# Counting edges into spans of 16 nodes with two counts in one PSUM cell, and edge messages as two float32r parts

### Which function is being tuned?

```python
msg = h[src] * norm[:, None]                                   # GCN, twice
out = jax.ops.segment_sum(msg, dst, num_segments=n_nodes)
...
e = relu(_bn(edge_attr @ ee_w1 + ee_b1, ee_g1, ee_bb1)) @ ee_w2 + ee_b2   # edge_attr: 200000 x 16
agg_edge = jax.ops.segment_sum(e, dst, num_segments=N)
h = h + agg_edge
neigh = jax.ops.segment_sum(h[src], dst, num_segments=N)       # GIN
```

### What was edited?

A span now holds 16 nodes, so there are 391 spans and 1563 + 391 - 1 steps. To keep a span's cells within a bank, source blocks 0 to 24 and 25 to 48 share cells: an edge from the second half is counted as 256 and not as 1. `hot_key` has 25 x 16 = 400 columns and takes a second scalar, the edge's worth, in the same instruction. ScalarE takes one span at a time out of PSUM as uint16. The dense pass reads the two bytes of a cell as two sources, with a step of two bytes, in 8 pieces of 6 or 7 source blocks and 17 groups (136 chunks in a pass). The edge messages are split: ScalarE's Relu writes a float32r high part, in two halves, VectorE subtracts it from the product for a float32r low part, and TensorE sums both with a float32r one-hot block. Two index rows are loaded in the pass and no longer in the prelude; the prelude counts the edges of each half for a test at the end of the first pass.

```diff
-NARROW = 8
+NARROW = 16
-BLOCK = SRCS * NARROW
+PAIRS = -(-SRCS // 2)
+FIRST_HALF = PAIRS * P
+BLOCK = PAIRS * NARROW
-UNIT = 2
-UNITRING = 4
+UNIT = 1
+UNITRING = 8
-SLOT = NARROW * 64
+SLOT = BANK
-GWIN = 46
+GWIN = 23
+PIECES = ((0, 7), (7, 6), (13, 6), (19, 6), (25, 6), (31, 6), (37, 6), (43, 6))
...
+                    link(dve, v.tensor_scalar(half, high, float(PAIRS), None, ALU.is_ge))
+                    link(dve, v.scalar_tensor_tensor(pair.bitcast(F32), half, -float(PAIRS), high, ALU.mult, ALU.add))
+                    link(dve, v.tensor_scalar(worth_out, half, 255.0, 1.0, ALU.mult, ALU.add))
...
-        staged = sb("staged", [P, 2, STAGE, UNIT, BLOCK], U8, tail)
+        staged = sb("staged", [P, 2, STAGE, UNIT, BLOCK], U16, tail)
...
                                 last = v.tensor_scalar(hot_key[:, h, k, :], key_iota[:],
-                                                       key_steps[:, bass.ds(i * (2 * BATCH) + (h * BATCH + k), 1)], None,
-                                                       ALU.is_equal)
+                                                       key_steps[:, bass.ds(i * (2 * BATCH) + (h * BATCH + k), 1)],
+                                                       worth_steps[:, bass.ds(i * (2 * BATCH) + (h * BATCH + k), 1)],
+                                                       ALU.is_equal, ALU.mult)
...
-                onehot = sb(f"onehot{layer}", [P, 2, 2 * GROUP, EWIN], F32, tail)
-                edge_msg = sb(f"edge_msg{layer}", [P, GROUP, 2, DIM], F32, tail)
+                onehot = sb(f"onehot{layer}", [P, 2, 2 * GROUP, EWIN], F32R, tail)
+                edge_msg = sb(f"edge_msg{layer}", [P, 2, GROUP, 2, DIM], F32R, tail)
...
-                src = raw[:, g % 2].rearrange("p (u s n) -> p s u n", u=GWIN, s=SRCS)[:, pieces[k]]
-                return ring[:, n % CRING].rearrange("p s (u n) -> p s u n", u=GWIN), src
+                at, size = PIECES[k]
+                half = k // FIRST_PIECES
+                src = raw[:, g % 2].bitcast(U8).rearrange("p (u s n c) -> p c s u n", u=GWIN, s=PAIRS, c=2)[
+                    :, half, at - half * PAIRS:at - half * PAIRS + size]
+                return ring[:, n % CRING, 0:size].rearrange("p s (u n) -> p s u n", u=GWIN), src
...
-                                nc.scalar.activation(edge_msg[:].rearrange("p r c d -> p r (c d)"),
-                                                     banks[:, 2:6, 0:2 * DIM], ACT.Relu).then_inc(s_msg, 1)
+                                for h in range(2):
+                                    nc.scalar.activation(message(0, h), products(h), ACT.Relu).then_inc(s_msg, 1)
...
+                    def low_parts(e):
+                        for h in range(2):
+                            dve.wait_ge(s_msg, 2 * e + h + 1)
+                            v.scalar_tensor_tensor(message(1, h), products(h), 0.0, message(0, h), ALU.max,
+                                                   ALU.subtract).then_inc(s_rest, 1)
...
+                            if 0 <= n - 4 < EDGE_GROUPS:
+                                add_sums(n - 4)
+                            if 0 <= n - 3 < EDGE_GROUPS:
+                                low_parts(n - 3)
                             if 0 <= n - 2 < EDGE_GROUPS:
                                 make_onehot(n - 2)
-                            if 0 <= n - 4 < EDGE_GROUPS:
-                                add_sums(n - 4)
...
-                        for s in range(SPLIT):
+                        at, size = PIECES[k]
+                        for s in range(size):
...
-                        pe.wait_ge(s_msg, e + 1)
                         pe.wait_ge(s_hot, e + 1)
+                        pe.wait_ge(s_rest, 2 * e + 2)
...
                             for c in range(2):
-                                last = nc.tensor.matmul(bank[6 + e % 2][:, r * EWIN:(r + 1) * EWIN],
-                                                        edge_msg[:, r, c, :], onehot[:, e % 2, 2 * r + c, :],
-                                                        start=(c == 0), stop=(c == 1))
+                                for part in range(2):
+                                    last = nc.tensor.matmul(bank[6 + e % 2][:, r * EWIN:(r + 1) * EWIN],
+                                                            edge_msg[:, part, r, c, :], onehot[:, e % 2, 2 * r + c, :],
+                                                            start=(c == part == 0), stop=(c == part == 1))
...
-        FIRST_PART = CHUNKS_ALL - 1
+        FIRST_PART = CHUNKS_ALL - 18
```

More of the change, by code:

```diff
@@ L31 @@
 U8 = mybir.dt.uint8
+U16 = mybir.dt.uint16
 ALU = mybir.AluOpType
@@ L85 @@
 TBUFS = 2
-CHUNKS_ALL = GROUPS * -(-SRCS // SPLIT)
+PIECES = ((0, 7), (7, 6), (13, 6), (19, 6), (25, 6), (31, 6), (37, 6), (43, 6))
+FIRST_PIECES = 4
+CHUNKS_ALL = GROUPS * len(PIECES)
+assert sum(n for _, n in PIECES) == SRCS and PIECES[FIRST_PIECES][0] == PAIRS
 CHUNK = 500
@@ L142, in program @@
         x1_dram = dram("x1_dram", (NODES, DIM))
-        counts = dram("counts", (P, NARROWS * BLOCK), U8)
+        counts = dram("counts", (P, NARROWS * BLOCK), U16)
         def by_window(ap):
@@ L240, in program @@
         key_steps = sb("key_steps", [P, BSLOTS], F32, first)
+        worth_steps = sb("worth_steps", [P, BSLOTS], F32, first)
         prelude = ExitStack()
@@ L255, in program @@
         falls = acc[0:WINDOW, 2 * HROWS:3 * HROWS]
+        node_cells = nodes[:].rearrange("p w d -> p (w d)")
+        src_all, upper = node_cells[:, 0:HROWS].bitcast(I32), node_cells[:, HROWS:2 * HROWS]
         one_row = spare[0:1].rearrange("p w d -> p (w d)")
@@ L300, in _ @@
                 link(dve, v.memset(end_narrow[:, NTILES - 1:NTILES], float(BSTEPS - 1)))
-                dve.wait_ge(s_dst, 32)
+                dve.wait_ge(s_dst, 48)
                 link(dve, v.tensor_tensor(falls, dst_all, dst_next, ALU.is_gt))
+                link(dve, v.tensor_scalar(upper, src_all, float(FIRST_HALF), None, ALU.is_ge, ALU.add,
+                                          accum_out=col[0:WINDOW, 1:2]))
                 v.tensor_reduce(col[0:WINDOW, 0:1], falls, AX.X, ALU.add).then_inc(s_falls, 1)
@@ L306, in _ @@
                 v.tensor_scalar(flags[:, 0:1], bank[0][0:1, 0:1], 0.0, None, ALU.is_equal)
+                v.tensor_copy(halves[:, 1:2], bank[0][0:1, 1:2])
+                v.tensor_scalar(halves[:, 0:1], bank[0][0:1, 1:2], -1.0, float(EDGES), ALU.mult, ALU.add)
             @block.tensor
@@ L504, in _ @@
                 windows, limits, ends = col_int[0:CB, 1, :], limit_int[:], col_int[0:UB, 3, :]
-                link(dve, v.tensor_scalar(limits, windows[:, QUEUE - 1::QUEUE], UNIT.bit_length() - 1, None,
-                                          ALU.arith_shift_right))
-                v.tensor_scalar(limits, limits, 1.0, None, ALU.add).then_inc(s_wrow, 1)
+                link(dve, v.tensor_scalar(windows, windows, NARROWS - 1, None, ALU.min))
+                v.tensor_scalar(limits, windows[:, QUEUE - 1::QUEUE], 1.0, None, ALU.add).then_inc(s_wrow, 1)
+                dve.wait_ge(s_wrow, 1)
                 v.tensor_scalar(windows, windows, RINGWINS - 1, SLOT.bit_length() - 1, ALU.bitwise_and, ALU.logical_shift_left).then_inc(s_wrow, 1)
@@ L603, in program @@
         got_rows = got_rows.bitcast(I32)
-        made_rows, at = arena_part(at, (RB, 1, SUPER))
+        made_rows, at = arena_part(at, (RB, 1, SUPER + P))
         far_row, at = arena_part(at, (1, 1, SUPER))
-        bits_rows, at = arena_part(at, (1, 1, SUPER))
+        bits_rows, at = arena_part(at, (1, 1, SUPER + P))
         bits_rows = bits_rows.bitcast(I32)
@@ L635, in _ @@
                     if kind == "wide":
-                        v.tensor_scalar(made, whole_row, w_wide[:, j:j + 1], None, ALU.subtract).then_inc(s_made, 1)
+                        v.tensor_scalar(made[:, 0:SUPER], whole_row, w_wide[:, j:j + 1], None,
+                                        ALU.subtract).then_inc(s_made, 1)
                         continue
                     src, dst = whole_row[:, 0:P], whole_row[:, P:]
-                    low_out, key_out = made[:, 0:P], made[:, P:]
-                    low, high, outside = bits_rows[:, 0, 0, 0:P], bits_rows[:, 0, 0, P:], far_row[:, 0, 0, 0:P]
+                    low_out, key_out, worth_out = made[:, 0:P], made[:, P:SUPER], made[:, SUPER:]
+                    low, high, pair = (bits_rows[:, 0, 0, c * P:(c + 1) * P] for c in range(3))
+                    half, outside = far_row[:, 0, 0, 0:P], far_row[:, 0, 0, P:]
                     dve.wait_ge(s_made, n)
@@ L650, in _ @@
                     link(dve, v.scalar_tensor_tensor(key_out, key_out, -float(MIDDLE), outside, ALU.add, ALU.add))
-                    link(dve, v.scalar_tensor_tensor(key_out, high, float(NARROW), key_out, ALU.mult, ALU.add))
+                    link(dve, v.scalar_tensor_tensor(key_out, pair.bitcast(F32), float(NARROW), key_out, ALU.mult,
+                                                     ALU.add))
```

(75 more changed lines are left out.)

17 lines of the change are left out of this document (8 added, 9 removed).

### Where does the old version spend its time?

The page is one execution under the profiler, slowest core; times in us unless marked ns, Lnnn a source line. Parts: engine busy times, 40 slices in busy tenths (PEclk is TensorE's granted clock), DMA queues, the critical chain, the costliest instruction groups (busy, mean ns, idle before and its releaser), DMA issues. The chain is left out here.

```text
span 3119.0 us, 51498 instructions
## 1 busy us (share of the span) xinstructions
PE 2204.7 (71%) x15623; PEld 1873.4 (60%) x15625; DVE 1507.0 (48%) x4417; ACT 1739.4 (56%) x1656; POOL 175.4 (6%) x101
## 2 busy tenths in 40 slices
PE   3832266566655655799999992799999950499971
PEld 1421144444433333699999992699999940499951
DVE  5975499998888777233333335233333255100001
ACT  0001114567878878566666651566666730399971
POOL 1584000000000000000000000000000010000000
PEclk9975599999988878799999996799999985799995
DMA  3321100011111111422222301422222211433302
GB/s 107 132 71 53 54 10 26 38 44 51 51 57 57 51 57 57 144 74 103 75 74 74 104 12 37 145 77 101 74 74 85 90 42 41 142 149 149 135 15 82
DMA packets 134249, 234.92 MB, mean 75 GB/s; under 512 B 24300, under 2 KB 109907, under 8 KB 127539
## 3 DMA queue, kind: packets, MB, share of 16 engines
q1 hardware_dynamic: 126420, 222.69, 20.4%
q0 software_dynamic: 7648, 9.87, 1.1%
HBM read 177.13 MB, written 55.26 MB: 75 GB/s over the span
## 5 line engine op out<-in xcount | busy, mean ns | idle before, releaser
L1250 PE MATMUL bank<-ring,parts 128*128 128x368 f32 x4998 | 905.8, 337 | 92.6 <-ACT ring L1177 75.9
L1250 PEld LDWEIGHTS bank<-ring,parts 128*128 128x128 f32 x4998 | 836.3, 190 | 121.3 <-issue 95.1
L1006 PE MATMUL bank<-hot_key,hot_low 128*128 128x392 bf16 x2352 | 528.1, 375 | 343.2 <-ACT bank L959 251.2
L1006 PEld LDWEIGHTS bank<-hot_key,hot_low 128*128 128x128 bf16 x2352 | 334.9, 148 | 536.6 <-issue 510.6
L1025 DVE TENSOR_SCALAR hot_key<-key_iota,key_steps 128x392 bf16<-128x392 bf16 x2352 | 569.2, 316 | 0.0
L1177 ACT ACTIVATE ring<-raw 128x2576 fp32r<-128x2576 uint8 x238 | 554.2, 2350 | 10.8 <-DMA raw<-counts 9.6
L957 ACT ACTIVATE staged<-bank 128x784 uint8<-128x784 f32 x391 | 321.6, 822 | 309.8 <-PE bank L1006 309.5
L1190 DVE TENSOR_TENSOR onehot<-node_iota,dst_steps 128x512 f32<-128x512 f32 x220 | 152.3, 692 | 613.9 <-PE bank L1272 613.9
L1272 PEld LDWEIGHTS bank<-onehot,edge_msg 128*128 128x128 f32 x3520 | 426.0, 193 | 8.8 <-ACT edge_msg L1166 8.8
L1272 PE MATMUL bank<-onehot,edge_msg 128*128 128x64 f32 x3520 | 420.3, 273 | 8.2 <-ACT edge_msg L1166 8.2
L1166 ACT ACTIVATE edge_msg<-bank 128x1024 f32<-128x1024 f32 x220 | 225.7, 1026 | 357.0 <-PE bank L1260 357.0
(11 more groups left out here) (206 smaller groups left out, 1110.1 us busy)
## 6 DMA issues: line engine op xcount, KB each, us to landing
raw<-counts SPq DMA_DIRECT2D x51, 2254.0 KB, 8.2
counts<-staged SPq DMA_DIRECT2D x97, 392.0 KB
attr_ring<-in_attr_tiles SPq DMA_DIRECT2D x880, 16.0 KB, 1.7
feat<-in_edge_attr SPq DMA_DIRECT2D x20, 625.0 KB
table<-nodes SPq DMA_DIRECT2D x3, 3125.0 KB
table_sb<-table SPq DMA_DIRECT2D x18, 448.0 KB, 6.5
nodes<-in_x SPq DMA_DIRECT2D x1, 3125.0 KB
x_rows<-in_x SPq DMA_DIRECT2D x1, 3125.0 KB
```

Source lines behind the costliest of these rows:

```text
L1006: last = nc.tensor.matmul(flat_banks[:, bass.ds(at, BLOCK)], hot_low[:, h, :, k], hot_key[:, h, k, :], start=False, stop=False, skip_group ...
L1250: last = nc.tensor.matmul(bank[g % 2][:, 0:GCOLS], parts[:, k * SPLIT + s, part, :], ring[:, n % CRING, s, :], start=(k == s == part == 0) ...
```

### How long did it take before?

| | |
|---|---|
| median of 3 runs | 3117.32 us (3114.38 to 3124.91) |
| the profiled execution: own time, span | 3120.74 us, 3119.0 us |
| busy, share of the span: PE, PEld, VectorE, ScalarE | 71%, 60%, 48%, 56% |
| `staged<-bank` on ScalarE, 784 columns, x391 | mean 822 ns |
| `bank<-empty` on ScalarE, 784 columns, x391 | mean 830 ns |
| `edge_msg<-bank` on ScalarE, 1024 columns, x220 | mean 1026 ns |
| `ring<-raw` on ScalarE, 2576 columns, x357 in three passes | mean 2344 to 2350 ns |
| `hot_key` on VectorE, 392 columns, x2352 | mean 316 ns |
| `onehot` on VectorE, 512 columns of float32, x220 | mean 692 ns |

### What was expected?

The prediction took VectorE to bind the counting stage almost throughout and TensorE to be never idle in the first two passes. From 3117 us it took 195 (counting) and 40 (messages): 2882 us, range 2790 to 2985 us.

### Faster or slower?

New time over old: 1.0239, so slower.

The changed kernel takes 3191.16 us (median of 4 runs, 3189.76 to 3198.95) against 3116.56 us (3114.38 to 3124.91): a ratio of 1.0239, 95% interval 1.0214 to 1.0265. It is slower by about 75 us; 2882 us was forecast.

What follows compares the result with a forecast made beforehand.

Steps and rivals of the forecast that it cites:

- the two dense passes with edge messages: First two passes, TensorE never idle: 0 to 100 us saved over 220 groups by float32r messages, 40 us counted.
- the counting stage: Stage of 868 us before the change: forecast at about 670 us after it, 195 us saved.
- this longer way from the products over Relu and subtraction to the sums: Edge messages in the dense passes: the longer way gives back some 0.1 us a group.
- a float32r record: Message matmuls on TensorE: 90 to 118 ns each, against 118 ns before, as the weight load stays.
- The mechanism: Counting stage: VectorE binds almost throughout, about 1315 steps at 0.33 us and 195 units at 1.2 us.
- if the second scalar is free: `hot_key` in the counting stage: condition for 1968 steps at nearly the same cost, 0.33 us a step.
- The fall to the float32 price: `hot_key` with two scalars at 0.54 us: eight steps 5.0 us, counting stage 1230 us, whole about 3440 us.
- ScalarE's limit late in the stage: Late counting stage: ScalarE's take and clear, 1.86 us a unit before, about 1.2 us after the change.
- the dense products: Dense passes: as many products as before; ScalarE's 136 smaller chunks cost some 4 us a pass, hidden in two.
- the part up to the first `hot_key`: The prelude, before the counting stage: stays about the same.

### Why was the prediction wrong?

The change was forecast to save 235 us and costs 75. The main cause: the two dense passes with edge messages lost 193 us (102 and 90), where 40 us saved had been forecast; that more than eats the 131 us gained in the counting stage, where 195 had been forecast. Of the 309 us between forecast and result these are about 233 and 64. With the messages in one float32 part and the table pieces asked for first, and the counting part of the change kept, the kernel took 3012.6 us, 104 us less than before the change; so the loss lies in those two things in the passes, and nowhere else of that size.

1. The low parts of the messages: a term that was mis-sized. The split makes VectorE subtract the rounded message from the product before TensorE may sum. The prediction put this longer way from the products over Relu and subtraction to the sums at "some 0.1 us a group", 22 us for 220 groups. Without the low parts, and with as many float32r matmuls, the kernel took 3063.2 us, 128 us less. The wait itself is about as long as forecast: in one turn of the trace the sums begin 0.11 us after the subtraction ends, 2.26 us after the dense matmuls begin and not 2.11. What the prediction did not count is the clock. With the wait, TensorE's granted clock falls to its lower level (1.2 in place of 2.4 GHz) 22 times, for 3.4 us each, in the 555.4 us behind the first group of the first pass (mean 0.93); without the low parts it stays at 1.00, and as many matmuls pass in 503.5 us. Of the 52 us between them, an estimate gives 37 us to the clock (22 times 3.4 us at half speed) and leaves 14 us to the wait, 0.13 us in each of 109 turns. The first groups give 12 to 16 us more a pass. That float32r as such lowers the clock, which I took for the likelier cause after the result, is refuted by that run. That the wait is what lets the clock fall, and not something else that VectorE's subtraction does to TensorE while it reads PSUM, is the plain reading of the trace, but it is not shown: the run took away both together.

2. The order of the DMA queue, which the prediction put at nothing, as it did not look at it. The change moved the loads of the edge features' tiles into the loop of the table pieces (parts of the node features, which each pass reads in at its start). In that queue each load of a piece now stands behind a load of tiles that waits for TensorE's products of an earlier group; and those stand behind sums that wait for VectorE, which works on the pieces in order. So in the first group a table piece is asked for only when the last one has been used: ScalarE waited 49.7 us for them, and the first eight turns took 94.7 us and not 48.5. With the pieces asked for first again, ScalarE waited 3.7 us, and the kernel took 3122.9 us, 68 us less, 34 us in each pass. The other part of the first group's loss came with the message split: with the queue put back the eight turns took 58.8 us, and with float32 messages as well 47.6. The tiles cannot simply all go behind the pieces: the last piece waits for VectorE, which by then waits for the low parts of group 2, so that group's tiles have to go ahead of it.

3. The message sums themselves. The prediction expected 90 to 118 ns for a float32r record (one matmul as the profile lists it) against 118 ns before, and counted 40 us saved on the messages. They take 1.87 us for 16 without waits, 117 ns, against 1.89 us: nothing is saved. The split does as many weight loads as float32 did by itself, and 16 of them take 1.92 us, as long as the sums, so they set the pace here. The Trainium skill ("TensorE: Matmul & The Clock Gate", section "LDWEIGHTS (loading the stationary operand)") gives the time of a weight load by its columns alone, as columns / 1.2 ns, which makes an estimate of 107 ns for 128. The trace comes near to it here, with 117 ns a record at 64 moving columns of float32r and 118 ns of float32; the feature products' loads, also of 128 columns but of 17 rows, came at 34 ns each (16 in 0.54 us).

4. The counting stage. The mechanism was right: fewer steps, and VectorE as the limit. The term that failed was "if the second scalar is free". `hot_key` took 381 ns and not 316. With one scalar the stage took 663 us, where 670 us had been forecast, and with it 738.5 us, so the second scalar made the stage about 75 us longer. The fall to the float32 price, which the prediction named as the way to a slower kernel, did not come; multiplying by a constant cost nothing (316 ns). It is the second read of a value from SBUF; whether the value's place, which the loop works out anew for each step, has a part in it was not tried. ScalarE's limit late in the stage is in part hidden by the slower `hot_key` and not removed: with one scalar TensorE waited 23 of 80 us there for ScalarE's clearing, and VectorE stood idle for 49 us of the stage in place of 11. That is why 64 ns for each of 1968 instructions come to 75 us and not to more.

5. The rest held, nearly: the dense products and the third pass hardly moved (287.0 to 288.1 us), and the part up to the first `hot_key`, which was to stay the same, grew by 9 us.

### What carries over to other kernels?

Where a stage keeps TensorE busy all the time at full clock, price a new producer in a turn by more than the wait it adds: here 0.13 us a turn cost three to four times that once the clock fell, while a producer that ended 0.88 us ahead of its consumer cost nothing. Look at the slack on the weight loads' row and at the granted clock, as a TensorE row with modelled ends still reads as 100% busy. When loads move to another place in a queue, write down for every wait in that queue what has to happen before it, and ask what prefetching it ends. A split of float32 into two float32r parts saves nothing where the weight loads set the pace, and two values packed into one cell are cheap only if the packing factor is not read as a second per-partition scalar in the instruction that bounds the stage.

### What did the runs show of the hardware?

- A second per-partition scalar from SBUF makes a VectorE tensor-scalar on 400 columns of bf16 64 ns longer (381 against 317 ns, x1968; 61 ns of busy time each, 599.9 against 479.8 us); a second operation with a constant adds nothing (316 ns).
- TensorE's granted clock fell again and again (0.58 over 4.1 us, then 1.00 over 16.4 us) in a stream that the profile shows as 100% busy, with waits on the weight loads' row of up to 0.3 us in a turn of 4.8 us, and twice of 0.6 us; the same number of matmuls without the low parts ran at 1.00.
- ScalarE's conversion of bytes with a step of two bytes costs what a dense one did: 2576 columns took 2354 ns after and 2344 to 2350 ns before.
